# A pipelined macaron block (feed-forward, windowed attention, feed-forward): another order of every engine's pieces, the global attention output accumulated in PSUM, and half of the second feed-forward one pass later

## The edit

Each engine's list of pieces is put in another order; no piece that remains computes anything else, but for these. The experts of the tiles 2 and 3 of stage e, their scaling and their sums are now done in stage f, one pass later. The global part is no longer a matmul of its own into Y0 with an add on VectorE: out_turned writes it turned into Y1 and accumulates the turned local part on it. The buffers og are gone. The gates wait until the deferred scaling has been read, add_bias waits for the last projection of the pass before, and normalise waits for the matmul that read its buffer. A helper, warm, is defined and never called.

```diff
 USES = {
-    "T": "e_xt b_nt a_xt g_gate b_lg g_loc g_gmt a_bias e_bias c_ot0 c_ot1 c_ot2 c_ot3 b_pgt b_vg".split(),
-    "Y0": "b_q b_v0 c_og0 a_exp0 c_wo0 c_og1 a_exp1 c_wo1 e_exp0 c_og2 a_exp2 c_wo2 e_exp1 c_og3 a_exp3 c_wo3 e_exp2 e_exp3".split(),
-    "Y1": "b_k b_v1 c_bt0 a_exp0 c_bt1 a_exp1 e_exp0 c_bt2 a_exp2 e_exp1 c_bt3 a_exp3 e_exp2 e_exp3".split(),
+    "T": "a_xt b_nt e_xt g_gate c_ot0 b_lg g_loc g_gmt a_bias e_bias c_ot1 c_ot2 c_ot3 b_pgt b_vg".split(),
+    "Y0": "f_exp2 b_q b_v0 f_exp3 a_exp0 a_exp1 e_exp0 a_exp2 a_exp3 e_exp1 c_wo0 c_wo1 c_wo2 c_wo3".split(),
+    "Y1": "f_exp2 b_k b_v1 f_exp3 c_bt0 a_exp0 a_exp1 e_exp0 a_exp2 a_exp3 e_exp1 c_bt1 c_bt2 c_bt3".split(),
...
             def add_bias(r):
                 pb = r.buf("b")
+                if r.ran("b", 2):
+                    pool.wait_ge(read["Y0"], r.emptied("Y0", "c_wo3", 1))
...
+            def whole(self):
+
+                return all(s in self.stages for s in "pabce")
...
+            def warm(r, n, use, full_rounds, other_rounds):
+
+                k = full_rounds if r.whole() else other_rounds
+                if k:
+                    pe.wait_ge(read[n], PLACES[n][use, r.i] + 1)
+                for _ in range(k):
+                    nc.tensor.matmul(bank[n][:, 0:SEQ], onesb[:, :], trib[:, :].unsqueeze(1).broadcast_to([P, TILES, P]), start=True, stop=True,
+                                     skip_group_check=True)
...
-            def global_out(r, t):
-
-                pe.wait_ge(read["Y0"], r.claim("Y0", f"c_og{t}"))
+            def out_turned(r, t):
+
                 pb = r.buf("c")
-                nc.tensor.matmul(Y0[:, 0:P], pgt[pb][:, t * P:(t + 1) * P], vge[pb][:, :, :].rearrange("p h d -> p (h d)"), start=True,
-                                 stop=True, skip_group_check=True).then_inc(full["Y0"], 1)
-
-            def out_turned(r, t):
-
-                pe.wait_ge(read["Y0"], r.emptied("Y0", f"c_og{t}"))
+                pe.wait_ge(read["T"], r.emptied("T", f"c_ot{t}"))
                 pe.wait_ge(read["Y1"], r.claim("Y1", f"c_bt{t}"))
-                nc.tensor.transpose(Y1[:, 0:P], og[t % 2][:, :], ident).then_inc(full["Y1"], 1)
+                nc.tensor.matmul(Y1[:, 0:P], vge[pb][:, :, :].rearrange("p h d -> p (h d)"), pgt[pb][:, t * P:(t + 1) * P], start=True,
+                                 stop=False, skip_group_check=True)
+                nc.tensor.matmul(Y1[:, 0:P], ol[t % 2][:, :, :].rearrange("p h d -> p (h d)"), ident, start=False, stop=True,
+                                 skip_group_check=True).then_inc(full["Y1"], 1)
...
+                if ("f_exp3", r.i) in PLACES["Y1"]:
+                    dve.wait_ge(read["Y1"], r.emptied("Y1", "f_exp3"))
                 dve.wait_ge(steps["g"], r.step("g", r.mark("g")))
                 nc.vector.scalar_tensor_tensor(out=rows(r, gms), in0=rows(r, top), scalar=0.5 / WSCALE, in1=each(r, prob),
...
             def normalise(r, t):
                 dve.wait_ge(full["T"], r.filled("T", f"c_ot{t}"))
+                if t >= 2:
+                    dve.wait_ge(full["Y1"], r.filled("Y1", f"c_bt{t - 2}"))
...
-            def add_global(r, t):
-
-                dve.wait_ge(full["Y0"], r.filled("Y0", f"c_og{t}"))
-                dve.wait_ge(read["T"], r.emptied("T", f"c_ot{t}"))
-                nc.vector.tensor_tensor(og[t % 2][:, :], ol[t % 2][:, :, :].rearrange("p h d -> p (h d)"), Y0[:, 0:P], ALU.add)\
-                    .then_inc(read["Y0"], 1)
-
             def attention_out(r, t):
...
+                if t == 0:
+                    dve.wait_ge(sems["x1b_ready"], r.nth("x1b_ready", 1, "c"))
                 dve.wait_ge(full["Y0"], r.filled("Y0", f"c_wo{t}"))
```

More of the change, by code:

```diff
@@ L504, in body @@
             def body(r):
-                p, a, b, d, e = (s in r.stages for s in "pabde")
+                p, a, b, d, e, f = (s in r.stages for s in "pabdef")
+                if p:
+                    rsqrt(r, 0, "p")
                 if b:
                     add_bias(r)
-                if p:
-                    rsqrt(r, 0, "p")
+                if f:
+                    combine_all(r, "f", 2)
+                    combine_all(r, "f", 3)
                 if r.i == 0:
@@ L514, in body @@
                     combine(r, 1)
+                    combine(r, 2)
                 if e:
@@ L517, in body @@
                 if a:
[L518 to L521, removed]
                     combine(r, 3)
+                    rsqrt(r, 1, "a")
                 if d:
@@ L716, in body @@
             def body(r):
-                g, a, b, c, e = (s in r.stages for s in "gabce")
+                g, a, b, c, e, f = (s in r.stages for s in "gabcef")
                 if c:
                     logits(r, "c", 0)
-                if e:
-                    turn(r, 2, "e_xt", "e")
+                    logits(r, "c", 1)
+                if a:
+                    turn(r, 0, "a_xt", "a")
+                if f:
+                    experts(r, 1, "f", 2)
                 if c:
-                    logits(r, "c", 1)
+                    logits(r, "c", 2)
+                    logits(r, "c", 3)
                 if b:
@@ L727, in body @@
                     weigh(r, 0)
-                if a:
-                    turn(r, 0, "a_xt", "a")
+                    weigh(r, 1)
+                if e:
+                    turn(r, 2, "e_xt", "e")
                 if b:
@@ L734, in body @@
                 if c:
-                    logits(r, "c", 2)
+                    weigh(r, 2)
+                    weigh(r, 3)
+                    weighed_turned(r, 0)
+                    logits(r, "c", 4)
+                    logits(r, "c", 5)
                 if b:
                     values(r)
+                    global_logits(r)
+                if f:
+                    experts(r, 1, "f", 3)
                 if c:
[L739 to L745, removed]
+                    weigh(r, 4)
+                    logits(r, "c", 6)
                 if g:
@@ L748, in body @@
                 if c:
-                    weigh(r, 3)
-                    logits(r, "c", 5)
+                    weigh(r, 5)
+                    logits(r, "c", 7)
                 if g:
@@ L753, in body @@
                 if c:
-                    weigh(r, 4)
+                    out_turned(r, 0)
                 if a:
                     bias(r, 0, "a")
-                if c:
-                    logits(r, "c", 6)
+                    experts(r, 0, "a", 0)
                 if e:
                     bias(r, 1, "e")
[L761 to L767, removed]
-                if a:
[L769 to L773, removed]
+                if a:
+                    experts(r, 0, "a", 1)
                 if b:
                     logits(r, "b", 0)
+                    logits(r, "b", 1)
+                if e:
+                    experts(r, 1, "e", 0)
                 if c:
[L777 to L781, removed]
+                    weighed_turned(r, 1)
                 if a:
[L783 to L786, removed]
+                    experts(r, 0, "a", 2)
                 if b:
                     logits(r, "b", 2)
-                if e:
-                    experts(r, 1, "e", 0)
-                if b:
                     logits(r, "b", 3)
+                if a:
+                    experts(r, 0, "a", 3)
                 if c:
-                    global_out(r, 2)
+                    weigh(r, 6)
                 if b:
@@ L797, in body @@
                 if c:
[L798 to L805, removed]
+                    weigh(r, 7)
                 if e:
                     experts(r, 1, "e", 1)
+                if c:
+                    weighed_turned(r, 2)
                 if b:
                     maxima_turned(r, 0)
+                    logits(r, "b", 5)
+                if c:
+                    project(r, 0)
+                    out_turned(r, 1)
+                    weighed_turned(r, 3)
+                    project(r, 1)
+                if b:
                     logits(r, "b", 6)
                 if c:
-                    global_out(r, 3)
+                    out_turned(r, 2)
                 if b:
@@ L815, in body @@
                 if c:
+                    project(r, 2)
+                if b:
+                    global_turned(r)
+                if c:
                     out_turned(r, 3)
-                if a:
-                    experts(r, 0, "a", 3)
+                if b:
+                    global_values(r)
                 if c:
                     project(r, 3)
[L821 to L828, removed]
                 if b:
@@ L940, in body @@
             def body(r):
-                g, a, b, c, e = (s in r.stages for s in "gabce")
+                g, a, b, c, e, f = (s in r.stages for s in "gabcef")
                 if c:
                     exp(r, 0)
+                    exp(r, 1)
+                if a:
+                    evacuate(r, "T", "a_xt", xt[0][:, :], T[:, :])
+                if f:
```

(119 more changed lines are left out.)

25 lines of the change are left out of this document (1 added, 24 removed).

## The computation

```python
x = x + 0.5 * ffn(layernorm(x))
x = x + attention(layernorm(x))
x = x + 0.5 * ffn(layernorm(x))

def attention(x):                     # 16 heads of 8, blocks of 64 tokens
    q, k, v = split(x @ w_qkv)
    # local: each token sees the keys from 32 before it to 31 after it
    out_local = softmax(where(window, q @ kn.T * scale, NEG)) @ vn
    # global: every token sees the first key of each of the 8 blocks
    out_global = softmax(q @ k[:, ::64].T * scale) @ v[:, ::64]
    return (out_local + out_global) @ w_out + b_out

def ffn(x):                           # 8 experts of 128 x 128, top 1, capacity 512
    probs = softmax(x @ wg); mask = one_hot(argmax(probs))
    locations = cumsum(mask) - mask   # over all tokens of all sequences
    mask = mask * (locations < 512)
    return sum over experts of probs * mask * (x @ W[e].T + b[e])
```

## Where the time went without the edit

| what | value |
|---|---|
| median of 3 runs | 496.01 us (494.04 to 503.61) |
| profiled execution | 496.61 us, span 494.8 us |
| mean granted TensorE clock | 0.932 of full speed |
| TensorE matmul / weight load busy | 369.1 us (75%) / 245.0 us (50%) |
| VectorE / ScalarE / GpSimd busy | 329.8 (67%) / 253.6 (51%) / 175.2 us (35%) |
| chain that ended last, by engine | VectorE 36%, TensorE 33%, ScalarE 18%, issue 10% |

### Profiler output for the unedited kernel

How to read it: one execution, slowest core, us unless ns; L and a number is a source line. 1 busy time by engine, 2 the same in 40 slices (tenths; PEclk the granted TensorE clock), 3 DMA queues, 4 the chain that set the end, 5 groups by cost and what they waited for, 6 DMA issues and landing times.

```text
span 494.8 us, 11599 instructions
## 1 busy us (share of the span) xinstructions
PE 369.1 (75%) x4387; PEld 245.0 (50%) x4387; DVE 329.8 (67%) x1001; ACT 253.6 (51%) x600; POOL 175.2 (35%) x255
## 2 busy tenths in 40 slices
PE   0645665987688878887889888888888876768664
PEld 0213333754475546554755465556555556555221
DVE  5672687479667876688557946884578554973553
ACT  0232323752484578457744676558635872265323
POOL 3353024022402573246403760277016720230325
PEclk9995788899799999999969998999899997999979
DMA  5600871370044005400450018000900063000000
GB/s 165 163 0 0 158 183 22 107 84 1 4 130 60 2 3 133 77 1 5 117 92 1 1 37 154 1 3 3 185 3 1 4 134 55 1 21 8 1 21 22
DMA packets 26723, 26.75 MB, mean 54 GB/s; under 512 B 3884, under 2 KB 22380, under 8 KB 26668
## 3 DMA queue, kind: packets, MB, share of 16 engines
q1 hardware_dynamic: 26668, 26.01, 25.1%
HBM read 17.09 MB, written 8.91 MB: 53 GB/s over the span
## 4 chain that ended last, share of the span: by engine, by line
DVE 36%; PE 33%; ACT 18%; issue 10%; POOL 2%; DVEq 0%; POOLq 0%; ACTq 0%
ACT scaled L865 9%; DVE rmax L1216 6%; PE bank_O L684 4%; PE bank_T L589 4%; PE bank_Y L610 3%; PE bank_Y L601 3%; ACT pr L880 3%; PE bank_S L665 3%; DVE acc L1145 3%; PE bank_Y L603 2%; PE bank_Y L602 2%; PE bank_T L547 2%; PE bank_T L693 2%; DVE acc L1128 2%; DVE xt_lo L1075 2%
## 5 line engine op out<-in xcount | busy, mean ns | idle before, releaser
L865 ACT ACTIVATE scaled<-bank_Y,gms 128x128 f32<-128x128 f32 x336 | 93.6, 375 | 99.9 <-PE bank_Y L603 99.8
L665 PE MATMUL bank_S<-qx,ks 114*128 114x128 f16 (+1 forms) x1024 | 83.0, 227 | 12.4 <-DVE rmax L1216 9.4
L665 PEld LDWEIGHTS bank_S<-qx,ks 114*128 114x128 f16 (+1 forms) x1024 | 68.2, 102 | 27.5 <-DVE rmax L1216 11.8
L1216 DVE TRANSPOSE_TENSOR_REDUCE rmax<-bank_S 128x32 f32<-128x1024 f32 x64 | 77.7, 1233 | 0.0
L880 ACT ACTIVATE pr<-bank_S 128x1024 f32<-128x1024 f32 x64 | 65.4, 1023 | 17.1 <-PE bank_S L665 17.1
L601 PE MATMUL bank_Y<-we_hi,xt_lo 128*128 128x512 f16 x128 | 51.1, 399 | 18.1 <-DVE odd L1145 5.2
L471 POOL TENSOR_TENSOR twos<-scaled 128x256 f32<-128x256 f32 x32 | 23.3, 729 | 108.0 <-ACT scaled L865 108.0
L459 POOL TENSOR_TENSOR rstd<-ve,mhalf 128x4 f32<-128x4 f32 x24 | 24.5, 1021 | 101.8 <-DVE ve L1047 101.2
L684 PE MATMUL bank_O<-pr,va 128*9 128x64 f32 x2048 | 45.2, 232 | 16.5 <-ACT osb L933 9.6
L602 PE MATMUL bank_Y<-we_hi,xt_hi 128*128 128x512 f16 x128 | 50.9, 398 | 0.0
L603 PE MATMUL bank_Y<-we_lo,xt_hi 128*128 128x512 f16 x128 | 50.5, 394 | 0.0
(11 more groups left out here) (118 smaller groups left out, 700.1 us busy)
## 6 DMA issues: line engine op xcount, KB each, us to landing
ks<-k_parts SPq DMA_DIRECT2D x16, 384.0 KB, 7.9
k_parts<-k SPq DMA_DIRECT2D x8, 432.0 KB, 2.8
q_parts<-q SPq DMA_DIRECT2D x8, 384.0 KB, 2.4
qx<-q_parts SPq DMA_DIRECT2D x16, 192.0 KB
ks<-in_k_rows SPq DMA_DIRECT2D x2, 1056.0 KB
qx<-in_q_rows SPq DMA_DIRECT2D x2, 1056.0 KB
x<-in_x SPq DMA_DIRECT2D x8, 256.0 KB, 4.2
out<-y SPq DMA_DIRECT2D x8, 256.0 KB, 7.7
```

Of the source, the lines that this page charges most:

```text
L665: last = nc.tensor.matmul(bank[s][:, c * P:(c + 1) * P], ks[pb][0:rows, c, n % 2, (n // 2) * P:(n // 2 + 1) * P], qx[pb][0:rows, c, :, n * ...
L865: last = nc.scalar.activation(scaled[f][:, t % 2, slot, :], bank[n][:, (e - first) * P:(e - first + 1) * P], ACT.Copy, scale=gms[:, t, f, ...
L1216: nc.vector.tensor_reduce(rmax[:, n // 4, :, n % 4, :], bank[s][:, :].rearrange("p (h v q) -> p h v q", v=2, q=32), AX.X, ALU.max, apply_t ...
```

## Measured

Change in run time: -9.5%.

The changed kernel takes 448.74 us (447.0 to 449.95) against 496.81 us before on the same chip: ratio 0.9047, 95% interval 0.899 to 0.9104.

The account below looks back on a forecast made before the run. The prediction took no engine as full and the time as lost at the seam between passes. Five full passes give 22 us, partial ones perhaps 3, less 3 for new waits: 496 - 22 = 474 us, 8 in 10 between 457 and 490.

Parts of the forecast that it names:

- No engine is full; the time lies in gaps: Where the change acts: a 50.8 us pass holds 42.1 us of TensorE, 37.3 of VectorE, 32.7 of ScalarE; time goes between passes.
- 4.2 us of scaling leave the chain at the end of each pass: ScalarE's scaling of the second feed-forward's last two tiles, 4.2 us, moves from before the first exp into the next pass.
- The accumulation saves four adds of 0.29 us, and a hop: Sum of global and local part: VectorE loses four adds of 0.29 us; matmul, add, transpose become one accumulation, hop unpriced.
- 47 to 48 us a full pass: Full pass: gates at about 20 us, some 22 us of VectorE to the last block maximum, 4 to 6 of gaps.
- 3 us from the partial passes: Passes in which only some stages run: perhaps 3 us gained, beside 22 us from five full passes.
- 3 us taken back for new waits: Allowance of 3 us off the gain; q and k about 3 us later, gates held until the deferred tile is scaled.
- The strongest way to the other side: ScalarE scales the deferred tile (2.2 us) before q and k, gates wait: about 502 us; slower by over 2%: 0.10.

## Review

### Why the prediction was right in direction and half in size

The main cause. The gain is what the three parts give together, and the runs show it step by step. With the new order alone, and GpSimd's sum of tile 1 of the second feed-forward taken ahead of the two rsqrt, the kernel took 487.6 us (ratio 0.987 to before). With the accumulation in PSUM added it took 466.0 (0.941). With the deferral as well, which lets that sum stand behind the rsqrt, it is the changed kernel with 448.7 (0.905). By the ratios that is 7, 23 and 18 us, and the mean of passes 3 to 7 goes 51.9, 49.6, 47.1, 45.2 us. The largest single piece is the accumulation: with the hop through PSUM bank Y0 put back alone the changed kernel took 472.4 us, 24 more. It is large in the new order, which places the projections behind each other at the end of the pass, among VectorE's block maxima. Neither the deferral nor the accumulation is good by itself in the old order: the deferral alone made 517.1 us, the accumulation alone 509.7. The full passes that lost most in them had a lower granted clock of TensorE than before, and no run separates that from the waits.

Point by point:

- **No engine is full; the time lies in gaps.** Right. VectorE's idle time in pass 4 fell from 13.5 to 7.4 us and TensorE's from 8.7 to 3.6, with nearly the same work. The waits of 6.06, 3.11 and 2.03 us for q and the two biases went.
- **4.2 us of scaling leave the chain at the end of each pass.** Wrong as a sum. Putting the two tiles of the second feed-forward back at the end of the pass, with the GpSimd sum ahead of the rsqrt, cost 1.9 us in each of passes 3 to 7. In the kernel before, VectorE's last layernorm ended 1.35 us after the first exp had started (233.14 against 231.79), so another chain of nearly the same length stood beside the scaling. A wait that ends last is worth no more than its distance to the next one.
- **The accumulation saves four adds of 0.29 us, and a hop.** The forecast named the hop from TensorE through PSUM to VectorE's add, and gave it no price. The trace of the kernel before has one: an add (into og) with 0.58 us of idle VectorE ahead of it is 0.87 us. Three in a row are 2.6 us a pass where VectorE sets the time; 2.9 was measured in passes 3 to 7 (48.1 us without the accumulation), and the passes around them lost besides.
- **47 to 48 us a full pass (20 us to the gates, 22 us of VectorE's work up to the last block maximum, 4 to 6 us of gaps).** Too long: 44.3 to 47.2, mean 45.2; only pass 5 came near, with 47.2. The mis-sized term is the gaps. The gates were 16.7 to 21.5 us into passes 3 to 7, and VectorE worked 21.7 to 22.0 us from there to the last block maximum, near the 20 and 22 of the forecast, but its idle time between them was 1.1 to 3.5 us (1.9 in pass 5) and not 4 to 6. The passes of before were also read a little long: the first exps of passes 7 and 8 came at 337.5 and 389.4 us and not at 338 and 391, so pass 7 took 51.8 us and not 53.0. Five passes gave 5 x 6.7 = 33.6 us and not 22; about 1 us a pass of it goes with TensorE's clock: the passes at a granted clock of 1.00 took 50.8 us before (one pass) and 45.4 us after (the mean of three), 5.4 us apart and not 6.7.
- **3 us from the partial passes.** The largest miss, 13 us. Passes 2 and 8, in which a part of the stages runs, gave 7.7 and 5.9 us, passes 0 and 1 gave 2.4 and the end 0.3, together 16.3. Pass 2 has neither stage e nor f, so order and accumulation act in it alone; without the accumulation it took 43.4 us and not 39.6. A change to the body of a pipeline acts in every pass that holds the changed stages, not only in the full ones.
- **3 us taken back for new waits.** The waits are there; what they cost was not measured. The forecast had q and k some 3 us later in the pass. It was 5 to 7 in passes 4 to 7: the first q instruction of VectorE came 7.6 us into pass 5 before and comes 14.4 us into it now. The DMA that takes the parts of k out and back is now on the chain that ended last, with 21% of it and 12.2 us of pass 5. TensorE waits only 0.92 us for ks in that pass, but 12.2 us over the whole execution, most of it in passes 2, 3 and 8 (2.7, 2.4 and 3.9 us). The gates wait for the deferred tile for next to nothing: it was scaled at 229.46, and the gates came at 229.85.

The strongest way to the other side, about 502 us, did not happen, yet it is what the old order makes of the deferral: with the deferral alone the two scalings stood in the chain ahead of nt (the normalised input of q and k) and the gates, and the kernel took 517.1 us, with TensorE's clock at 0.86 in its passes 5 to 7 beside that.

### What to carry to other kernels

Price a hop between engines through PSUM by its rows (idle time plus the instruction), and multiply it by its count where the receiving engine sets the time; in the old order taking the same hop out gained nothing (509.7 us), and a wait that ends last is worth only its distance to the next chain. When part of a change is undone to measure it, look at the trace for orders in other engines that were made for that part: here one sum on GpSimd, behind the wrong rsqrt, cost 31 us and would have passed for the worth of the deferral. Compare passes at the same granted clock before a difference is put down to an order.

### What the runs showed of the hardware

VectorE and GpSimd hold each other up. Four layernorm instructions of 128 x 128 on VectorE take 1.11 us while GpSimd is idle, and also beside its rsqrt of 128 x 4; they take 3.19 and 2.77 us while GpSimd adds arrays of 128 x 128 to 128 x 512. GpSimd in pass 5 of the changed kernel, while VectorE's layernorms run from 213.16 to 216.35 and from 220.58 to 223.35:

```profile
213.11 1.28 POOL L492 TENSOR_TENSOR fours<-scaled 128x512 f32<-128x512 f32 x1
214.47 0.73 POOL L496 TENSOR_TENSOR twos<-fours 128x256 f32<-128x256 f32 x1
215.28 0.46 POOL L498 TENSOR_TENSOR ones<-twos 128x128 f32<-128x128 f32 x1
...
220.11 1.27 POOL L492 TENSOR_TENSOR fours<-scaled 128x512 f32<-128x512 f32 x1
```

GpSimd's own additions were not slowed by the layernorm (1.28, 0.73 and 0.46 us, as elsewhere). With GpSimd kept away from the second layernorm that one took 1.11 us, and the subtractions for q and k, which then ran beside GpSimd, 1.30 and 1.75 us instead of 0.68. There GpSimd was slowed as well: two of its additions took 1.72 and 1.05 us instead of 1.27 and 0.73. The Trainium skill has this in "SBUF — State Buffer", section "Who interferes with whom": the two engines share a pair of ports, and whichever gets it first keeps it for a whole instruction. The traces agree in that tensor_scalar and tensor_tensor with operands in SBUF are the ones slowed, while the block maxima, which read PSUM, kept their 1.2 us in every kernel.

What this costs here was not measured: holding back part of GpSimd's work moved the collision from the layernorm to q and k and left the passes at 45.2 us. Whether a list that keeps both sums away from VectorE's SBUF instructions would gain was not tried.

An idle stretch of TensorE can cost more than its length. In the kernel before with the deferral alone TensorE was busy for 0.46 us of 2.2 us, and its granted clock then stood at 0.50, 1.2 GHz of 2.4, for 6.8 us; four transposes took 1.12 us there and 0.66 at 1.00.
